# Combination weights repeated over the experts' units by transfers instead of products with a selection matrix

### Which function is being tuned?

```python
scores = xf @ gate_w.T + gate_b + bias
top_scores, top_idx = jax.lax.top_k(scores, 2)
gates = jax.nn.softmax(top_scores, axis=-1)
comb = sum(one_hot(top_idx, 8) * gates[..., None], axis=1)     # tokens x 8 experts
h = silu(einsum('td,ehd->teh', xf, w1) + b1)                    # 8 experts x 176 units
y = einsum('teh,edh->ted', h, w2) + b2
out = einsum('ted,te->td', y, comb)
```

### Which lines change?

The selection matrix, its load, its rounding and the eleven products go. VectorE writes the whole weights (not split) into columns 32 to 39 of `comb` as well, so that the turning puts them into partitions 32 to 39; the turning comes one pre-activation earlier. ScalarE copies those eight rows from PSUM to `combF` and releases the queue of SyncE, which issues 18 transfers from SBUF to SBUF: for each chunk, and each expert in it, one row of 512 weights (2 KB, one partition) is repeated over that expert's partitions of `share`. `weigh` waits for its chunk's transfers and reads `share` from SBUF. `combT` shrinks from 128 to 16 partitions.

```diff
-        selr, at = place("selr", [P, MH], F32R, at)
+        combF, at = place("combF", [P, GW], F32, at)
...
-        sel, at = place("sel", [P, MH], F32, region_w)
-        b2s, at = place("b2s", [P, D], F32, at)
+        b2s, at = place("b2s", [P, D], F32, region_w)
+        share, at = place("share", [P, 3, GW], F32, at)
         assert at <= after_raw
         wch, at = place("wch", [P, KC, 4 * D], F32R, after_raw)
+        share_rest, end = place("share_rest", [P, MC - 3, GW], F32, after_raw)
         wcl, at = place("wcl", [P, KC, 4 * D], F32R, at)
+        assert end <= at
...
+        def share_of(c):
+            return share[:, c] if c < 3 else share_rest[:, c - 3]
+
+        def experts_of(c):
+
+            rows = range(c * P, (c + 1) * P)
+            return [(e, max(rows[0], e * EH) - c * P, min(rows[-1] + 1, (e + 1) * EH) - c * P)
+                    for e in range(rows[0] // EH, rows[-1] // EH + 1)]
...
-            sp.wait_ge(S["sel_clear"], 2)
-            sp.dma_start(sel[0:2 * E, :], sel_in).then_inc(S["sel_raw"], 16)
-            sp.dma_start(b2s[0:E, :], b2).then_inc(S["sel_raw"], 16)
-            sp.dma_start(b2s[E:2 * E, :], b2).then_inc(S["sel_raw"], 16)
+            sp.wait_ge(S["b2_clear"], 1)
+            sp.dma_start(b2s[0:E, :], b2).then_inc(S["b2_raw"], 16)
+            sp.dma_start(b2s[E:2 * E, :], b2).then_inc(S["b2_raw"], 16)
+
+            sp.wait_ge(S["r_whole"], 1)
+            for c in range(MC):
+                for e, low, high in experts_of(c):
+                    row = combF[LOW + e:LOW + e + 1, :].unsqueeze(1).to_broadcast([1, high - low, GW])
+                    sp.dma_start(share_of(c)[low:high, :], row).then_inc(shared[c], 16)
...
-            def select(c):
-
-                if c >= 2:
-                    pe.wait_ge(S["e_mult"], c - 1)
-                pe.matmul(ps[:, T0 + c % 2, :], selr[:, c * P:(c + 1) * P], combT[:], start=True, stop=True) \
-                    .then_inc(S["e_sel"], 1)
...
-            for i in range(10, MC + 6):
+            for i in range(10, MC + 5):
                 expert_pre(i)
             pe.wait_ge(S["r_comb"], 1)
             for t in range(GT):
                 last = pe.transpose(ps[:, T1, tokens(t)], comb[:, t, :].bitcast(F32), ident[:])
             last.then_inc(S["r_turned"], 1)
-            expert_pre(MC + 6)
-            expert_pre(MC + 7)
+            for i in range(MC + 5, 2 * MC):
+                expert_pre(i)
             pe.wait_ge(S["r_copied"], 1)
-            pe.wait_ge(S["sel_hi"], 1)
-            select(0)
-            select(1)
-            expert_pre(MC + 8)
-            select(2)
-            expert_pre(MC + 9)
-            expert_pre(MC + 10)
             pe.wait_ge(S["rt_lo"], 2)
             pe.wait_ge(S["w2_lo"], 2)
-            for c in range(MC):
-                if c + 3 < MC:
-                    select(c + 3)
-                if c < MC - BY_TILE:
-                    expert_down(c)
+            for c in range(MC - BY_TILE):
+                expert_down(c)
             last_downs()
...
-            act.activation(selr[:], sel[:], ACT.Copy).then_inc(S["sel_hi"], 1)
...
-            for i in range(8, MC + 6):
+            for i in range(8, MC + 4):
                 silu(i)
             act.wait_ge(S["r_turned"], 1)
-            act.activation(combT[:], ps[:, T1, :], ACT.Copy).then_inc(S["r_copied"], 1)
-            for i in range(MC + 6, MC + 9):
+            act.activation(combF[LOW:LOW + E, :], ps[LOW:LOW + E, T1, :], ACT.Copy).then_inc(S["r_whole"], 1)
+            silu(MC + 4)
+            act.activation(combT[:], ps[0:2 * E, T1, :], ACT.Copy).then_inc(S["r_copied"], 1)
+            for i in range(MC + 5, MC + 9):
...
+            dve.tensor_copy(comb[:, :, LOW:LOW + E].bitcast(F32), pick1[:])
...
-                dve.wait_ge(S["e_sel"], c + 1)
-                dve.tensor_tensor(hidd[:, c, :], hidd[:, c, :], ps[:, T0 + c % 2, :], ALU.mult).then_inc(S["e_mult"], 1)
+                dve.wait_ge(shared[c], 16 * len(experts_of(c)))
+                dve.tensor_tensor(hidd[:, c, :], hidd[:, c, :], share_of(c), ALU.mult).then_inc(S["e_mult"], 1)
```

More of the change, by code:

```diff
@@ L60 @@
 BY_TILE = 3
+LOW = 32
 ENDS = ((0, 1), (2,), (3,))
@@ L175, in build_program @@
         comb, at = place("comb", [P, GT, P], F32R, at)
-        combT, at = place("combT", [P, GW], F32R, at)
+        combT, at = place("combT", [2 * E, GW], F32R, at)
         assert at <= region_w, at - region_w
@@ L262, in update_piece @@
             return U - UA if U < UB else U - UB if U < UC else U - UC if U < UD else U - UD
-        names = ("ident_made consts late_consts wk_raw wq_raw wv_raw wc_raw w1_raw w2_raw sel_raw out_stored "
+        names = ("ident_made consts late_consts wk_raw wq_raw wv_raw wc_raw w1_raw w2_raw b2_raw out_stored "
                  "idle_ready half_ready wa_hi wa_lo "
@@ L275, in build_program @@
                  "c_o c_sq c_ocopied c_ou c_hsum c_hrstd0 c_root c_hrstd1 c_gated o_turned o_hi o_lo wo_done "
-                 "w1_hi w1_lo w2_hi w2_lo sel_hi rt_hi rt_lo r_consts r_bias r_scores r_scored r_best r_found "
-                 "sel_clear comb_clear r_comb_hi r_chain r_gap r_second r_comb r_turned r_copied "
-                 "e_pre e_silu e_sel e_mult e_hi e_lo e_down e_tile"
+                 "w1_hi w1_lo w2_hi w2_lo rt_hi rt_lo r_consts r_bias r_scores r_scored r_best r_found "
+                 "b2_clear comb_clear r_comb_hi r_chain r_gap r_second r_comb r_whole r_turned r_copied "
+                 "e_pre e_silu e_mult e_hi e_lo e_down e_tile"
                  ).split()
@@ L284, in build_program @@
         sc_loaded = [ctx.enter_context(nc.semaphore(f"sc_loaded{s}")) for s in range(RING)]
+        shared = [ctx.enter_context(nc.semaphore(f"shared{c}")) for c in range(MC)]
         block = ctx.enter_context(nc.Block())
@@ L653, in expert_bias @@
                 tk = slice(t * P, (t + 1) * P)
-                pe.matmul(sum_of_tile(t), combT[:, tk], b2l[:], start=True, stop=False, skip_group_check=True)
-                pe.matmul(sum_of_tile(t), combT[:, tk], b2h[:], start=False, stop=False, skip_group_check=True)
+                pe.matmul(sum_of_tile(t), combT[:, tk], b2l[0:2 * E, :], start=True, stop=False, skip_group_check=True)
+                pe.matmul(sum_of_tile(t), combT[:, tk], b2h[0:2 * E, :], start=False, stop=False, skip_group_check=True)
             def expert_down(c):
@@ L914, in _ @@
             act.activation(gwh, gw[:], ACT.Copy).then_inc(S["rt_hi"], 1)
-            act.wait_ge(S["sel_raw"], 48)
+            act.wait_ge(S["b2_raw"], 32)
             act.activation(b2h[:], b2s[:], ACT.Copy).then_inc(S["rt_hi"], 1)
             act.preload_act_table(ACT.Silu)
-            act.activation(selr[:], sel[:], ACT.Copy).then_inc(S["sel_hi"], 1)
             def silu(i):
@@ L1572, in _ @@
             pool.wait_ge(S["wc_lo"], 2)
-            pool.memset(sel[:], 0.0).then_inc(S["sel_clear"], 1)
-            pool.memset(b2s[:], 0.0).then_inc(S["sel_clear"], 1)
+            pool.memset(b2s[:], 0.0).then_inc(S["b2_clear"], 1)
             for k in range(KC):
```

### Where does the old version spend its time?

The page is one execution under the profiler, slowest core; times in us unless marked ns, Lnnn a source line. Parts: engine busy times, 40 slices in busy tenths (PEclk is TensorE's granted clock), DMA queues, the critical chain, the costliest instruction groups (busy, mean ns, idle before and its releaser), DMA issues.

```text
span 260.4 us, 4127 instructions; the slowest of 8 cores (259.0 to 260.4 us)
## 1 busy us (share of the span) xinstructions
PE 247.3 (95%) x1473; PEld 212.4 (82%) x1473; DVE 180.0 (69%) x410; ACT 126.5 (49%) x236; POOL 94.1 (36%) x121
## 2 busy tenths in 40 slices
PE   8999689999999999999989999999999979999993
PEld 6878449888888888888878888889878648999993
DVE  4799888988989864418796343358954686547765
ACT  2589923556555433432604424654342754565323
POOL 3157457686686730004490003602200431510003
PEclk9999999999999999999999999999999999999999
DMA  5963300233230014000000048000000000000002
GB/s 142 228 179 113 121 0 7 63 116 114 74 109 9 3 10 191 3 0 0 3 0 0 0 161 302 2 3 0 0 0 3 0 0 4 0 0 3 0 3 81
DMA packets 8355, 13.30 MB, mean 51 GB/s; under 512 B 1392, under 2 KB 7424, under 8 KB 8080
## 3 DMA queue, kind: packets, MB, share of 16 engines
q1 hardware_dynamic: 8336, 13.05, 16.6%
HBM read 12.52 MB, written 0.52 MB: 50 GB/s over the span
## 4 chain that ended last, share of the span: by engine, by line
PE 77%; DVE 8%; ACT 5%; DMA 4%; issue 3%; SPq 1%; POOL 0%; DVEq 0%; ACTq 0%
PE ps L363 24%; PE ps L365 23%; PE ps L364 23%; DMA pk<-packed 3%; PE ps L373 2%; DMA x<-x_in 1%; PE ps L379 1%; PE ps L644 1%; DVE xn L989 1%; ACT qT L804 1%; PE ps L518 1%; DVE ps L1081 1%; PE ps L557 1%; DVE xl L997 1%; ACT ps L769 1%
## 5 line engine op out<-in xcount | busy, mean ns | idle before, releaser
L363 PE MATMUL ps<-xl,wfh 128*128 128x512 f32 (+1 forms) x136 | 52.5, 386 | 2.7 <-DVE xl L997 1.4
L364 PE MATMUL ps<-xh,wfh 128*128 128x512 f32 (+1 forms) x136 | 51.8, 381 | 0.0
L365 PE MATMUL ps<-xh,wfl 128*128 128x512 f32 (+1 forms) x136 | 51.7, 380 | 0.0
L823 ACT ACTIVATE hh<-hid 128x512 fp32r<-128x512 f32 x32 | 20.2, 632 | 48.9 <-DVE hid L1154 48.9
L1160 DVE TENSOR_TENSOR hl<-hid,hh 128x512 fp32r<-128x512 f32 x32 | 29.4, 919 | 15.4 <-ACT hh L823 15.4
L365 PE MATMUL ps<-wfh,hl 128*128 128x256 f32 x128 | 36.2, 283 | 0.0
L364 PE MATMUL ps<-wfh,hh 128*128 128x256 f32 x128 | 36.2, 283 | 0.0
L363 PE MATMUL ps<-wfl,hh 128*128 128x256 f32 x128 | 36.0, 281 | 0.0
L1513 POOL TENSOR_TENSOR weight<-code,sc 128x384 f32<-128x384 fp8e4 x32 | 32.2, 1027 | 9.2 <-DVE code L1056 9.2
L1154 DVE TENSOR_TENSOR hid<-hid,ps 128x512 f32<-128x512 f32 x32 | 21.6, 676 | 19.8 <-PE ps L365 12.5
L363 PEld LDWEIGHTS ps<-xl,wfh 128*128 128x128 f32 x136 | 25.6, 188 | 7.5 <-DVE hid L1154 1.7
(11 more groups left out here) (211 smaller groups left out, 561.6 us busy)
## 6 DMA issues: line engine op xcount, KB each, us to landing
pk<-packed SPq DMA_DIRECT2D x16, 192.0 KB, 2.4
sc<-scales SPq DMA_DIRECT2D x16, 192.0 KB
w1raw<-w SPq DMA_DIRECT2D x1, 1408.0 KB, 8.4
w2raw<-w SPq DMA_DIRECT2D x1, 1408.0 KB, 12.4
x<-x_in SPq DMA_DIRECT2D x4, 256.0 KB, 4.8
wcraw<-wl SPq DMA_DIRECT2D x1, 1024.0 KB, 6.4
waraw<-wqkv SPq DMA_DIRECT2D x3, 256.0 KB, 4.4
out<-x SPq DMA_DIRECT2D x4, 128.0 KB, 1.8
```

What stands on the lines that cost most here:

```text
L363: pe.matmul(dst, ah, bl, start=start and k == 0, stop=False, skip_group_check=not group_check)
L364: pe.matmul(dst, ah, bh, start=False, stop=False, skip_group_check=not group_check)
L365: last = pe.matmul(dst, al, bh, start=False, stop=stop and k == n - 1, skip_group_check=not group_check)
L823: act.activation(hh[n % SLOTS][:], hid[par][:], ACT.Copy).then_inc(S["hid_hi"], 1)
```

### What were the times without the change?

| what | before |
|---|---|
| median of 3 runs | 262.16 us (262.0 to 262.62) |
| profiled execution: its time, span of its slowest core | 262.15 us, 260.4 us |
| TensorE busy over the span | 247.3 us (95%) |
| VectorE, ScalarE, GpSimd busy | 180.0, 126.5, 94.1 us |
| from 200 us on: selection products (L644) | 11, 4.3 us busy, mean 404 ns |
| from 200 us on: weighing (L1411), remainder (L1417) | 11 each, mean 687 ns and 686 ns |
| from 200 us on: rounding to the high part (L948) | 11, mean 630 ns |
| first and last selection product begin | 234.0 us, 249.6 us |
| granted TensorE clock from 195 to 255 us | 1.00 |

### What was predicted before the run?

TensorE bounded the expert stage before; now single-partition reads would: from 233 us, 122 us of transfers end near 355, plus 2.0 and 8.1 make a 365 span, about 355 with a path a tenth better. Predicted 355 us, range 257 to 385.

### What happened to the run time?

Slower: a run takes 33.9% more time than it did.

| | before | after |
|---|---|---|
| median time | 262.34 us (262.0 to 262.62, 4 runs) | 351.05 us (350.37 to 352.62, 4 runs) |
| ratio | | 1.3394, 95% interval 1.3362 to 1.3425 |
| profiled execution: time, span of the slowest core | 262.15 us, 260.4 us | 350.37 us, 348.5 us |
| TensorE busy over the span | 247.3 us (95%) | 261.5 us (75%) |

A forecast was written before the change was run, and what follows sets the result against it.

The forecast's parts named there:

- one row's home: Source partition of the SBUF transfers: expected to serve about one engine's path, not sixteen, so 2.88 MB cannot be hidden.
- The estimate of some 350 us: Whole kernel, by the Trainium skill's 27.2 GB/s for a port of eight partitions: 2.88 MB take 106 us.
- The size of the rate: Transfers from one partition: up to 23.6 GB/s for one path, 122 us for 2.88 MB; a path might do a tenth better.
- The start and the first share: Expert stage: transfers released about 232.8 us, first share there near 235 to 236, against a first weighing at 234.50.
- The end: After the transfers: 2.0 us for last weighing, copy and remainder, then the 8.1 us from 252.33 to the end.
- The sum: Whole span: transfers from 233 to near 355, then 2.0 and 8.1 us, 365; about 355 with a path a tenth better.
- The gain of 2.5 us from the eleven selection products: TensorE's stream in the expert stage: eleven selection products leave the chain, each 0.23 us, 2.5 us together.
- The rival: Transfers: reads of one row not limited by where it lies, shares ahead of TensorE, kernel 259.7 us; chance of faster 0.37.
- two cases: Whole kernel: one row's place serves about one path, 355 us, or reads are not limited by place, 259.7 us.

### Why was the prediction right, and where its terms were off?

**The main cause.** The kernel went from 262.34 to 351.05 us because each of the 18 transfers reads one partition, and the place that holds it gives some 27 GB/s to all engines together. In the trace of the changed kernel a chunk of 262,144 bytes arrives about every 9.63 us (27.2 GB/s), TensorE and VectorE stand waiting for it, and the last of eleven chunks is weighed at 336.12 us instead of 250.11. The prediction had said this: one row's home serves about one engine's path and not sixteen, so that the transfers can't be hidden and the kernel takes 355 us. With every row read from its own partition instead, the same transfers ran at up to 238 GB/s and the kernel took 264.09 us.

**What "the place" is.** It is a group of four adjacent partitions, not one partition: four copies of a row in adjacent partitions gave 25 to 29 GB/s together at first (322.65 us in all; why the rate later rose to 43 to 69 is not shown), four copies spread four partitions apart gave 98 to 102 (276.92 us). The Trainium skill (SBUF — State Buffer, Door 1: The DMA port swizzle) has the partitions on 16 ports, neighbours in fours on one port, at about 27.2 GB/s each; the 9.63 us step agrees with it. The estimate of some 350 us from that figure came nearer than the 355 that the prediction took from rows. That partitions 32 apart share a port too, as the Trainium skill says, was not tried.

**The size of the rate.** The prediction took 23.6 GB/s, one engine's share of the fullest slice of the kernel before, and then allowed a tenth for that mean's gaps: 26. Measured: 27.2. From the first issue at 230.73 to the last weighing at 336.12 the 2.88 MB took 105.4 us, where the prediction's term was 122 us, or some 111 with the tenth. No row tied what one place gives to what one engine moves; that the two lie so close is luck.

**The start and the first share.** The transfers were to be released about 232.8 us; the first was issued at 230.73. Some 0.9 us of these 2.1 us is a shorter feed-forward stage (see the gain below), the rest mostly that the two profiled cores differ: in the kernel before, the eight cores split the weights between 229.5 and 230.9 us. The first share was to land near 235 to 236 us by the time of a 128 KB store; it came at 242.6, 11.8 us after its issue, because the slow source already held for it. This costs nothing of its own, being part of the 105 us.

**The end.** From the start of the last weighing to the end of the span the prediction had 10.1 us (2.0 for weighing, copy and remainder, and the 8.1 us of before). It took 12.4 us (336.12 to 348.5): after the long waits the granted clock was 0.50, that is 1.2 GHz, and products that begin 0.12 us apart at 2.4 GHz began 0.21 us apart for some 5 us.

**The sum.** The start 2.3 us early against the 233 us of the sum and the end 2.3 us long cancel, so the span of 348.5 us lies under the some 354 us of the prediction's sum by the transfers alone. That sum is a span, while the time measured is 1.9 us longer than its span (350.37 against 348.5), which the prediction left out; this too brought the two closer.

**The gain of 2.5 us from the eleven selection products.** The changed kernel would not have had it. With the transfers left out it took 263.82 us, no faster than before. The prediction overlooked that the change also cuts the turned weights from 128 partitions to 16, so that the bias products read 16 rows between products of 128: a token tile of the first chunk took 0.96 us instead of 0.59, and on five cores of eight the clock then fell to one half for some microseconds. With the 128 rows put back, still without transfers, the kernel took 259.72 us against 262.09, 2.4 us faster. That this is the size forecast is luck. Only 1.4 us of it lies in the expert stage, where TensorE now stops 0.59 us ahead of the first chunk, so that not all of the 2.5 us came through; another 0.9 us comes from the feed-forward stage, where GpSimd no longer spends 1.30 us on clearing the selection matrix and a pair of VectorE operations beside it takes 1.77 us instead of 2.73. The prediction had put that clearing at nothing. In the kernel before, the cut to 16 rows alone cost 2.1 us (264.62 us, ratio 1.0079). The Trainium skill (TensorEngine Tiling (Array Packing), Key Properties) says that changing the tiling mode drains TensorE. Whether a product of 16 rows among products of 128 is such a change is not shown here, and the trace doesn't show what TensorE does in the extra 0.37 us of a tile.

**The rival.** If reads of one row were not limited, 259.7 us. The kernel without transfers takes as much with 128-row products (259.72), by the two gains just told and not by the eleven products alone. As the change stands it would have been about 264, even with spread sources (264.09), and no faster than before. Spread sources together with 128-row products were not tried. The range, from 257 to 385 us, was as wide as two cases 90 us apart made it; the trace of before had no transfer with a single source row to choose between them.

### What carries over to other kernels?

A transfer that repeats one SBUF row does not run at the rate of a transfer over all partitions: count the bytes read from each group of four partitions against about 27 GB/s, or spread copies of the row over several groups first (four gave 98 to 102 GB/s here). A product with a 0/1 matrix that costs 0.23 us of TensorE for 128 x 512 values was not beaten here by moving 256 KB, not even from spread sources, though there the sixteen-row bias products cost time as well. And when a change also trims an operand "for free", look at the trimmed instruction in its stream: sixteen rows between products of 128 cost 2.1 us here.

### What did the runs show of the hardware beyond what was expected?

- SyncE's queue is held up by slow transfers: an issue of L367 took 6.0 us in the median and up to 9.6, as the view of that line shows (duration ns min/median/max).

```profile
L367 SPq DMA_DIRECT2D share_rest<-combF x13: 1302/5962/9569, 248.3 to 315.0; - x13
```

- DMA engines held back by a source count as busy: the changed kernel shows a share of 0.90 at 27 GB/s (the last two figures of the line), the run with rows from their own partitions 0.70 at 238 GB/s. A high DMA share alone says nothing of the rate.

```profile
260.00:270.00 10.00, 3.49 (x15) 2.93 (x14) 1.29 (x2) 0.63 (x1) 0.00 (x0) 0.50 0.90 27
```

- Transfers whose source has an outer dimension of four kept about a quarter of the sixteen engines busy (0.23 to 0.28). In the run with spread copies that is some 23 to 24 GB/s for each busy engine (98 GB/s at 0.26, 102 at 0.28), near the 23.6 of the fullest slice of the kernel before; so its 98 to 102 GB/s may be what four engines give, and say nothing on whether four groups could give more.
- Going from products of 128 rows to products of 16 and back costs TensorE's stream about 0.37 us (0.96 us a token tile instead of 0.59), though the columns are the same 256.
- VectorE's pair of operations that overlaps GpSimd's clearing of a 128 x 1408 tile takes 2.73 us and ends 0.14 us after it; where that clearing is left out the pair takes 1.77 us, on all eight cores.
